# The attention mix of a chunk moved from two slots to three behind its exponentials, with a sixth buffer for the weights' parts

**Trace summary.** One profiled execution on the slowest core, in us unless ns is written; L12 is line 12 of the kernel. 1 busy time (PEld: TensorE's weight loads), 2 busy tenths in 40 slices (PEclk: granted clock), 3 DMA queues, 4 the chain that ended last, 5 costly groups with the idle time before them and its releaser, 6 DMA issues.

```text
span 668.7 us, 24885 instructions; the slowest of 8 cores (663.9 to 668.7 us)
## 1 busy us (share of the span) xinstructions
PE 554.6 (83%) x10325; PEld 463.3 (69%) x10325; DVE 514.8 (77%) x1534; ACT 438.0 (65%) x1087; POOL 367.7 (55%) x418
## 2 busy tenths in 40 slices
PE   0687456798889888889888898888888999999993
PEld 0465134677777677767777776777777898888883
DVE  3689687788888888888888888888865676666664
ACT  2598266778877878787888778787884333333331
POOL 2388356778877886887788778867884000000000
PEclk9999667999999999999999999999997999999997
DMA  7900000000000000000000000000000121111111
GB/s 161 207 3 1 0 1 1 2 3 2 2 2 3 2 3 3 2 2 2 2 3 2 2 3 3 2 3 2 3 3 2 39 54 26 27 27 27 27 26 26
DMA packets 12805, 11.96 MB, mean 18 GB/s; under 512 B 2705, under 2 KB 12690, under 8 KB 12690
## 3 DMA queue, kind: packets, MB, share of 16 engines
q1 hardware_dynamic: 12258, 10.33, 6.9%
q10 hardware_dynamic: 432, 0.02, 0.0%
HBM read 6.15 MB, written 4.19 MB: 15 GB/s over the span
## 4 chain that ended last, share of the span: by engine, by line
PE 47%; ACT 27%; DVE 14%; issue 7%; POOL 1%; DVEq 0%; ACTq 0%; POOLq 0%
PE bank L1051 13%; PE bank L1030 11%; ACT probs L808 8%; ACT probs_hi L806 7%; PE bank L972 6%; PE bank L957 6%; ACT t_ig L833 4%; PE bank L983 3%; DVE chunk_max L512 3%; ACT t_c L842 2%; DVE two_c L614 2%; DVE h_hi L624 2%; DVE i_g L611 2%; PE bank L1070 2%; PE bank L922 2%
## 5 line engine op out<-in xcount | busy, mean ns | idle before, releaser
L349 POOL TENSOR_TENSOR probs_lo<-probs,probs_hi 128x512 f16<-128x512 f32 x256 | 292.0, 1166 | 60.6 <-ACT probs L808 60.3
L512 DVE TENSOR_REDUCE chunk_max<-bank 128x1 f32<-128x512 f32 x256 | 175.2, 684 | 30.8 <-PE bank L957 28.0
L806 ACT ACTIVATE probs_hi<-bank 128x512 f16<-128x512 f32 x256 | 161.8, 632 | 13.7 <-PE bank L972 12.8
L808 ACT ACTIVATE probs<-bank 128x512 f32<-128x512 f32 x256 | 163.9, 640 | 0.0
L972 PE MATMUL bank<-queries,keys 128*128 128x128 f16 x1024 | 103.0, 225 | 35.3 <-ACT probs L808 33.3
L1030 PE MATMUL bank<-l_hi,U_lo 128*128 128x128 f16 x672 | 131.9, 220 | 0.0
L1030 PE MATMUL bank<-l_hi,U_hi 128*128 128x128 f16 x672 | 130.6, 220 | 0.0
L1030 PE MATMUL bank<-l_lo,U_hi 128*128 128x128 f16 x672 | 130.6, 220 | 0.0
L957 PE MATMUL bank<-keys,queries 128*128 128x512 f16 x256 | 101.6, 397 | 18.4 <-DVE chunk_max L512 17.8
L983 PE MATMUL bank<-vals,probs_hi 128*128 128x66 f16 x1024 | 94.7, 193 | 13.7 <-POOL probs_lo L349 13.1
L972 PEld LDWEIGHTS bank<-queries,keys 128*128 128x128 f16 x1024 | 66.5, 100 | 55.8 <-ACT probs L808 52.9
(11 more groups left out here) (186 smaller groups left out, 1323.1 us busy)
## 6 DMA issues: line engine op xcount, KB each, us to landing
x_all<-in_x_dram SPq DMA_DIRECT2D x16, 256.0 KB, 8.8
out_dram<-y_out SPq DMA_DIRECT2D x64, 64.0 KB, 2.1
V_raw<-in_L_ffn_V_i_dram SPq DMA_DIRECT2D x1, 256.0 KB, 8.9
U_raw<-in_L_ffn_U_i_dram SPq DMA_DIRECT2D x1, 256.0 KB, 8.5
V_raw<-in_L_ffn_V_c_dram SPq DMA_DIRECT2D x1, 256.0 KB, 7.8
U_raw<-in_L_ffn_U_c_dram SPq DMA_DIRECT2D x1, 256.0 KB, 7.6
V_raw<-in_L_ffn_V_o_dram SPq DMA_DIRECT2D x1, 256.0 KB, 7.1
U_raw<-in_L_ffn_U_o_dram SPq DMA_DIRECT2D x1, 256.0 KB, 6.7
```

The source lines that it names most:

```text
L349: pool.tensor_tensor(probs_lo[:, k % PARTS, :], probs[:, k % FULL, :], probs_hi[:, k % PARTS, :], ALU.subtract).then_inc(low_done, 1)
L512: V.tensor_reduce(chunk_max[:, c:c + 1], (peak_ps if u else first_peak_ps)[:, :], AX.X, ALU.max).then_inc(peak_read, 1)
L806: A.activation(probs_hi[:, k % PARTS, :], score_ps[k % 2][:, :], ACT.Exp, bias=LN_SHIFT, scale=score_scale)
L808: A.activation(probs[:, k % FULL, :], score_ps[k % 2][:, :], ACT.Exp, bias=LN_SHIFT, scale=score_scale).then_inc(exp_done, 1)
```

**Timings so far.**

| what | us |
|---|---|
| time, median of 3 runs (669.75 to 670.73) | 670.13 |
| the profiled execution's own time | 670.6 |
| its span on the slowest core (cores: 663.9 to 668.7) | 668.7 |
| TensorE matmuls busy | 554.6 (83%) |
| VectorE busy | 514.8 (77%) |
| ScalarE busy | 438.0 (65%) |
| GpSimd busy | 367.7 (55%) |
| low parts, GpSimd L349, 256 of 1166 ns | 292.0 |
| both exponentials, ScalarE L806 and L808, 512 instructions | 161.8 + 163.9 |
| TensorE idle ahead of L983, the first matmul of a mix | 13.7, of it 13.1 put down to the low part |
| TensorE idle ahead of L972, the scores | 35.3, of it 33.3 put down to the exponential |

**Task.**

```python
def conv(x):                       # x normalised over its 256 channels
    q, k, v = (relu(x @ W + b) for W, b in ((Wq, bq), (Wk, bk), (Wv, bv)))   # 4096 x 32 each
    attn = softmax(q @ k.T)        # 4096 x 4096
    return relu((attn @ v) @ Wo + bo)

x = x + conv(layernorm(x))
t = x.reshape(8, 4096, 256)
# LSTM over layernorm(t): at every step
#   i, f, o = sigmoid(x_t @ U + h @ V + b), g = tanh(x_t @ U_c + h @ V_c + b_c)
#   c = h * c + i * g;  h = o * tanh(c)
t = t + lstm(layernorm(t))
```

**Patch.** The mix of a chunk is issued three slots behind its exponentials, and the last three chunks of a tile are mixed in slots 0 to 2 of the next. The two tiles of the weights' parts have six buffers each. The copy of the finished mix goes from slot 2, behind the other work of the slot, to slot 3, between its exponentials and the LSTM's activations. The places of turning and projecting stay.

```diff
-    MIX_LAG = 2
-    FULL, PARTS = 3, 5
+    MIX_LAG = 3
+    FULL, PARTS = 3, 6
 
     LEAD = 5
-    WHEN = {'copy_mix': (2, 2), 'turn_mix': (3, 2), ...
+    WHEN = {'copy_mix': (3, 1), 'turn_mix': (3, 2), ...
```

More of the change, by code:

```diff
@@ L52, in metaformer_layer @@
     FIRST_OUT = KEPT + 2
-    MIX_LAG = 2
-    FULL, PARTS = 3, 5
+    MIX_LAG = 3
+    FULL, PARTS = 3, 6
     LEAD = 5
-    WHEN = {'copy_mix': (2, 2), 'turn_mix': (3, 2), 'copy_turned': (4, 0), 'project': (4, 2), 'attended': (4, 1), 'stats': (5, 1), 'roots': (5, 0), 'norm': (7, 0), 'turn_tokens': (8, 0), 'high': (8, 1), 'low': (8, 1), 'turn_max': (6, 1), 'row': (6, 2)}
+    WHEN = {'copy_mix': (3, 1), 'turn_mix': (3, 2), 'copy_turned': (4, 0), 'project': (4, 2), 'attended': (4, 1), 'stats': (5, 1), 'roots': (5, 0), 'norm': (7, 0), 'turn_tokens': (8, 0), 'high': (8, 1), 'low': (8, 1), 'turn_max': (6, 1), 'row': (6, 2)}
     STEP = {'state': 2, 'output': 3, 'gates': 3, 'cell': 3, 'tanh': 4, 'hidden': 5, 'inputs_o': 3, 'inputs_0': -3, 'inputs_1': -3}
```

**Forecast.** The prediction took a loop through the turned mix, normalised token, exponentials and TensorE's slots 2 and 3, without low parts, to bound each tile. 32 tiles at 13.14 us plus untouched remaining LSTM steps gave 670.0 us, between 668.3 and 671.4.

**Effect.** The edit cost 0.56% of the run time.

The changed kernel takes 675.58 us (median of 17 runs), the kernel before 670.73 us in the same series. The ratio is 1.0056, with a 95% interval of 1.0039 to 1.0073: slower by a little over half a per cent. Left out of every ratio and mean are the runs in which a die had a lower clock throughout, and one run of the changed kernel of 680.54 us, in which core 5 alone was long (678.7 us, the other seven at most 670.2).

A forecast was written before the change was run, and what follows sets the result against it.

The forecast's parts named there:

- What holds the loop: Turned mix, projection, normalised token, exponentials of chunks 7, 0, 1, then TensorE's slots 2 and 3 (about 3.2 us): 13.14 us a tile.
- The wait of 0.32 us: Slot 7's mix waiting for its low part; removing it only lengthens TensorE's waits for ScalarE, saving nothing.
- 32 tiles at 13.14 us as before: The forecast's sum: every tile keeps its period and the remaining LSTM steps stay untouched, giving 670.0 us.
- Later state products: In slot 2 the mix goes ahead of them; they end some 0.23 us later, leaving 0.2 us until the gates' activation.
- way to a slower kernel: Slot 2's later state products spill whole into the loop: 31 tiles add 7 us, 677 us; slower by over 0.2%: 0.13.

**Why the prediction was wrong.**

**The main cause.** The kernel is slower because TensorE's clock falls to half in single tiles, behind a stretch that the change made emptier (busy for 1.99 of 3.40 us, 2.32 before). In the profiled execution of the changed kernel 11 tiles between 130 and 490 us, on five of the eight cores, have such a fall, 3.4 us at a granted clock of 0.50, and take 14.71 us instead of 13.15; the kernel before has none there. Two runs show it from both sides. With a useless matmul of 446 columns added behind the mix in each of slots 0 and 1 of the changed kernel the falls between 130 and 490 us are gone and it takes 669.88 us, ratio 0.9991 (0.9978 to 1.0004). With the wait for the low part in slot 7 taken out of the kernel before, and the low-part products of that one chunk with it, the falls appear in 19 tiles and it takes 675.96 us, ratio 1.0102 (1.0071 to 1.0133).

**What holds the loop: right.** The prediction said that a tile's period of 13.14 us is set by the turned mix, its projection, the normalised token, three pairs of exponentials and TensorE's slots 2 and 3, and that no low part lies in it. After the change the median tile is still 13.15 us, and ScalarE's waits for the token and the turned mix are 0.69 and 1.18 us (0.69 and 1.19 before).

**The wait of 0.32 us moves and saves nothing: right, and not followed up.** The prediction said that TensorE's wait for the low part, ahead of the mix in slot 7, goes into its waits for ScalarE, and it did. The idle time ahead of the mix fell from 13.7 to 1.5 us and that ahead of the scores rose from 35.3 to 45.7 us. The prediction took "saves nothing" for "costs nothing".

**The step that failed: "32 tiles at 13.14 us as before".** This sum took TensorE's speed as given. In the kernel before, TensorE is busy for 2.32 of the 3.40 us ahead of slot 2; with the wait moved into that stretch it is 1.99. Behind it the granted clock fell to 0.50 in 11 tiles, and slots 2 and 3, whose matmuls are in the loop, made the tile longer by 1.56 us each time. The Trainium skill, in "TensorE: Matmul & The Clock Gate" under "Part 1: The HAM clock gate", says that a monitor of the engine's busy state switches its clock between half and full rate. The trace agrees on the levels: 0.50 and 1.00 in the stretches shown.

**How 11 long tiles become 4 to 5 us.** They add 11 times 1.56, or 17 us, over eight cores, about 2.1 us a core; the mean of all core spans over many runs rose by 2.3 us. But they fall unevenly. Core 5 had four and a span of 674.3 us; core 7 had none up to 490 us and a span of 666.1. The difference of 8.2 us is 6.2 us of core 5's four falls and 3.3 us of its later first tile (copy of the turned mix at 105.2 against 101.9 us), less 1.3 us, above all because core 7 has a fall at 494.9 us that makes its last tile but one 1.6 us longer than core 5's. The metric is the slowest core, and the mean of the slowest rose by about 4.1 us. The prediction had not asked what an event that strikes single cores does to a maximum over eight.

**Later state products and the buffers: rightly held to cost nothing.** The prediction's way to a slower kernel, 7 us from state products that spill into the loop in every tile, did not happen: in a tile without a fall the gates' activation starts 1.72 us ahead of the copy of the turned mix both before (301.72 and 303.44) and after (210.00 and 211.72). The kernel before with six buffers took 670.15 us, ratio 1.001, so the buffers alone cost nothing; the changed kernel with the copy of the mix put back to its old place was still slower than the kernel before, ratio 1.0047.

**What stays open.** With the low-part products of chunks 6 and 7 left out of the kernel before, the stretch was busy for 2.12 of 3.40 us, and no tile between 130 and 490 us had a fall, where I had expected some; it took 670.85 us. In its last tile but one, two cores had a fall behind 2.11 and 2.06 of about 3.41 us, and a third had none behind 2.06. So the busy time of the stretch alone does not decide. Why a fall strikes one tile and not the next, which has the same instructions at the same distances, is not shown either; the traces show only that in the changed kernel all 11 begin at one point of the tile, 9.72 to 9.81 us behind the copy of the turned mix. The Trainium skill says in the same section that the monitor looks at the engine in turns that run free of the kernel's start, so that the same kernel meets them at another point in each run; the falls at changing tiles and cores are in keeping with that, and no run here tests it. Nor was it tried whether work moved from slot 7 into slot 0, in place of useless work, keeps the clock.

**What to carry to other kernels.**

An idle gap that is off the critical path is not free to move: look at how busy TensorE is in the stretch to which it goes, above all where critical matmuls follow. When medians per tile are unchanged and the time is not, compare the tiles one by one on every core, with the granted clock beside them, before looking for a new wait. Where the time is that of the slowest of eight cores, a rare event on single cores counts for more than its mean: here about 4.1 against 2.3 us.

**What the runs showed of the hardware.**

TensorE can lose its full clock without any long idle time: ahead of the fall on core 5 of the changed kernel its waits were 0.28, 0.43 and 0.70 us, with matmuls between them. Two matmuls a tile that nothing reads, each put into a wait for ScalarE (0.43 us became 0.23, and 0.70 became 0.50), made the changed kernel faster by 0.8% (669.88 against 675.58 us, from two series). And the falls come in rows: on core 5 they begin at 221.52, 262.48, 395.60 and 436.56 us, twice 40.96 us apart. Three tiles, one of them lengthened, take 41.0 us (14.71 and twice 13.15), and the third tile later has the next fall 0.05 us nearer to its copy of the turned mix (9.80, then 9.75 us). That the lengthened tile brings about the next fall in this way is my reading; no run tests it.
